# Inverting 32-row blocks by outer products, narrower filter tiles, and copies shared from chunk 11

**Profiler page.** The page is one execution under the profiler, slowest core; times in us unless marked ns, Lnnn a source line. Parts: engine busy times, 40 slices in busy tenths (PEclk is TensorE's granted clock), DMA queues, the critical chain, the costliest instruction groups (busy, mean ns, idle before and its releaser), DMA issues. The chain is left out here.

```text
span 1489.8 us, 24847 instructions
## 1 busy us (share of the span) xinstructions
PE 1292.6 (87%) x8361; PEld 980.0 (66%) x8361; DVE 955.9 (64%) x1701; ACT 675.6 (45%) x1233; POOL 540.7 (36%) x459
## 2 busy tenths in 40 slices
PE   3889646659999999948999999978999999999995
PEld 1444446648888888737787778865767777777553
DVE  4899749948999999934676666666622222222396
ACT  2655239947777777723333443321113332323223
POOL 3555600013555555533322233211324444444210
PEclk9999778879999999968999999998999999999997
DMA  4698697763333323402223322124011111121353
GB/s 94 156 238 233 198 247 190 191 187 93 100 91 93 95 81 92 127 8 70 72 89 103 103 65 64 48 72 130 15 57 61 64 62 63 64 64 61 106 172 129
DMA packets 147244, 158.19 MB, mean 106 GB/s; under 512 B 63408, under 2 KB 112144, under 8 KB 145616
## 3 DMA queue, kind: packets, MB, share of 16 engines
q1 hardware_dynamic: 134320, 123.63, 28.2%
q0 software_dynamic: 8224, 29.11, 7.7%
q10 hardware_dynamic: 4608, 4.20, 0.8%
HBM read 104.59 MB, written 42.86 MB: 99 GB/s over the span
## 5 line engine op out<-in xcount | busy, mean ns | idle before, releaser
L2642 DVE TENSOR_TENSOR hidden<-unit_psum,gate 128x352 f32<-128x352 f32 x71 | 37.3, 525 | 202.8 <-ACT gate L2605 202.8
L2023 POOL TENSOR_TENSOR scores<-scores,score_max 128x1024 f32<-128x1024 f32 x32 | 60.7, 1896 | 190.9 <-DVE score_max L1952 190.9
L534 PE MATMUL proj_psum<-filtered 128*128 128x512 f32 x192 | 92.3, 627 | 33.9 <-DMA filtered<-in_xT 26.6
L1877 ACT ACTIVATE scoresT<-mix_attend_psum 128x512 f32<-128x512 f32 x64 | 38.0, 598 | 177.6 <-PE mix_attend_psum L1771 177.6
L605 PE MATMUL proj_psum<-window,arena 128*128 128x128 f32 x512 | 75.0, 313 | 49.0 <-ACT filtered L724 25.3
L2419 POOL DMA_INDIRECT arena<-x_rows,token_of_slot x71 | 68.9, 970 | 121.0 <-PE unit_psum L2531 104.1
L724 ACT ACTIVATE filtered<-proj_psum 32x512 f32<-32x512 f32 x168 | 98.6, 587 | 30.5 <-PE proj_psum L605 26.5
L605 PEld LDWEIGHTS proj_psum<-window,arena 128*128 128x128 f32 x512 | 71.4, 226 | 52.5 <-issue 49.5
L2556 PE MATMUL unit_psum<-wd,hiddenT 128*128 (+1 forms) x426 | 104.0, 380 | 0.7 <-ACT hiddenT L2613 0.7
L753 DVE SCALAR_TENSOR_TENSOR filtered<-proj_psum,conv_taps,filtered 128x508 f32<-128x508 f32 (+1 forms) x144 | 95.0, 732 | 14.7 <-ACT filtered L652 14.7
L2537 PE MATMUL unit_psum<-wg,rowsT 128*128 x284 | 97.1, 465 | 0.6 <-ACT rowsT L2599 0.6
(11 more groups left out here) (285 smaller groups left out, 3189.5 us busy)
## 6 DMA issues: line engine op xcount, KB each, us to landing
arena<-in_fir SPq DMA_DIRECT2D x32, 384.0 KB, 4.1
neg_decay_blocks<-in_gw1s POOLq DMA_DIRECT2D x8, 1280.0 KB, 10.5
ndg<-filtered SPq DMA_DIRECT2D x8, 1024.0 KB, 6.0
arena<-ndg SPq DMA_DIRECT2D x16, 512.0 KB, 3.8
arena<-in_ctxT SPq DMA_DIRECT2D x16, 512.0 KB, 3.8
arena<-outs SPq DMA_DIRECT2D x32, 256.0 KB, 2.9
window<-value SPq DMA_DIRECT2D x32, 192.0 KB, 4.1
filtered<-in_xT SPq DMA_DIRECT2D x8, 512.0 KB, 7.3
```

Of the source, the lines that this page charges most:

```text
L534: mm = pe.matmul(psum[:, pair_bank(n, p, m % 2), :], wqkv[m // KD][:, k, (m % KD) * 128:(m % KD) * 128 + 128], xT[:, u, k, :], start=(k == ...
L2023: pool.tensor_tensor(sc[:, i % 2, t, :, :], sc[:, i % 2, t, :, :], wide(mx[:, t, :], [128, XH, L], 2), ALU.subtract).then_inc(shifted[t], 1)
```

**Old kernel.**

- time, median of 3 runs (lowest to highest): 1490.98 us (1488.46 to 1493.8)
- profiled execution: time, span in the trace: 1491.53 us, 1489.8 us
- busy over the span: PE, DVE, ACT, POOL: 1292.6, 955.9, 675.6, 540.7 us
- inversion on VectorE (L863, L867), first start to last end: 216.4 to 296.1 us
- matmuls of chunks 2, 11, 12, 13, 14, 15 begin: 211.1, 275.4, 282.8, 290.1, 297.4, 304.8 us
- VectorE's last copy out of PSUM ends: 314.4 us
- first instructions of the next stage: 317.6 us
- DMA in 240 to 250 us: share 0.75, 186 GB/s

**Task.**

```python
attn = jnp.where(strict, -(kb @ sw(k)), 0.0)          # strictly lower triangular, 32 x 32
T = jnp.linalg.inv(jnp.eye(chunk) - attn)             # 128 (batch, head) pairs x 4 blocks
u = T @ v
w = T @ kb
...
paths = jnp.stack([_dwconv(v, fir_s), _dwconv(v, fir_m), _dwconv(v, fir_l), delta_path, v], axis=3)   # 3, 15 and 64 taps
```

**Patch.** The inverse is built from the last column down: for column j, the solved row j is multiplied with the column of decays, an outer product that is added to the rows above j. Sums run by adds instead of reductions. The tile of taps of a channel is 96 columns instead of 128: its fourth group of 32 columns, which held zeros, is not loaded, and the matmul, still 128 columns wide, reads the first columns of the next channel's tile in its place (for the last channel of a half a zeroed strip). VectorE takes part of the copies in chunks 0, 1 and 11 to 15, eight of twelve in an odd chunk and four in an even one.

```diff
-        prod = arena(M, 0, 3 * 1024)
-        toep = arena(M, 3 * 1024, 2, TC, (NFIR + 1) * QUART)
+        prod = arena(M, 0, NC * CB * CB // 4)
+        TAPW = NFIR * QUART
+        toep = arena(M, 3 * 1024, 2, TC * TAPW + QUART)
...
-        SHARED_CHUNKS = {0, 1, NFC - 2, NFC - 1}
+        SHARED_CHUNKS = {0, 1, *range(11, NFC)}
...
-                eng.dma_start(toep[0:REACH, w, :, :].rearrange("p c n -> p (c n)"), M.fir_dram[2 * n + w]).then_inc(toep_in[w], 16)
+                eng.dma_start(toep[0:REACH, w, 0:TC * TAPW], M.fir_dram[2 * n + w]).then_inc(toep_in[w], 16)
...
-                        mm = pe.matmul(fir_psum[:, half_of(n), TC * w + c, :], toep[:, w, c, :],
+                        mm = pe.matmul(fir_psum[:, half_of(n), TC * w + c, :], toep[:, w, TAPW * c:TAPW * c + 128],
                                        window[:, u, :, TC * w + c, :], start=True, stop=True)
...
-            def solution_rows(i, part):
-
-                half = CB // 2
-                if i <= half:
-                    blocks, first, last_k = slice(2 * part, 2 * part + 2), 0, i
-                else:
-                    blocks, first, last_k = slice(0, NC), half * part, (half, i)[part]
-                count = (blocks.stop - blocks.start, last_k - first, i - first)
-                at = part * NC * half * CB
-                p = prod[:, at:at + count[0] * count[1] * count[2]].rearrange("p (c k j) -> p c k j", c=count[0], k=count[1])
-                return p, inv[:, blocks, first:last_k, first:i], wide(nd[:, blocks, i, first:i], [128, *count], 2), inv[:, blocks, first:last_k, i]
+            def spread(j, part):
+                blocks, solved = slice(2 * part, 2 * part + 2), slice(j, CB)
+                shape = [128, 2, j, CB - j]
+                at = part * NC // 2 * CB * CB // 4
+                p = prod[:, at:at + math.prod(shape[1:])].rearrange("p (c k i) -> p c k i", c=2, k=j)
+                return p, wide(inv[:, blocks, j, solved], shape, 2), wide(nd[:, blocks, j, 0:j], shape, 3), inv[:, blocks, 0:j, solved]
 
             dve.wait_ge(nd_in, 32)
-            for i in range(1, CB):
+            for j in range(CB - 1, 0, -1):
                 for part in range(2):
-                    if i == CB // 2 + 1:
-                        dve.wait_ge(inv_row[1 - part], i - 1)
-                    if i > 1:
-                        dve.wait_ge(inv_row[part], i - 1)
-                    p, solved, decays_of_row, row = solution_rows(i, part)
-                    dve.tensor_tensor(p, solved, decays_of_row, ALU.mult).then_inc(inv_mul[part], 1)
+                    p, row, decays_of_row, above = spread(j, part)
+                    if j < CB - 1:
+                        dve.wait_ge(inv_row[part], CB - 1 - j)
+                    dve.tensor_tensor(p, row, decays_of_row, ALU.mult).then_inc(inv_mul[part], 1)
                 for part in range(2):
-                    p, solved, decays_of_row, row = solution_rows(i, part)
-                    dve.wait_ge(inv_mul[part], i)
-                    dve.tensor_reduce(row, p, AX.X, ALU.add).then_inc(inv_row[part], 1)
+                    p, row, decays_of_row, above = spread(j, part)
+                    dve.wait_ge(inv_mul[part], CB - j)
+                    dve.tensor_tensor(above, above, p, ALU.add).then_inc(inv_row[part], 1)
...
-            pool.memset(toep[REACH:128, :, :, :], 0.0).then_inc(blank, 1)
+            pool.memset(toep[REACH:128, :, :], 0.0)
+            pool.memset(toep[0:REACH, :, TC * TAPW:TC * TAPW + QUART], 0.0).then_inc(blank, 1)
...
-    fir = np.zeros((REACH, len(FIRS) + 1, QUART, D), np.float32)
+    fir = np.zeros((REACH, len(FIRS), QUART, D), np.float32)
```

More of the change, by code:

```diff
@@ L2773 @@
                     fir[p, i, t, :] = f[name][:, taps - 1 - (t + HALF - p)]
-    fir = fir.reshape(REACH, (len(FIRS) + 1) * QUART, 2 * NFC, TC).transpose(2, 0, 3, 1).reshape(2 * NFC, REACH, TC * (len(FIRS) + 1) * QUART)
+    fir = fir.reshape(REACH, len(FIRS) * QUART, 2 * NFC, TC).transpose(2, 0, 3, 1).reshape(2 * NFC, REACH, TC * len(FIRS) * QUART)
     stat_scale = np.array([[1 / DV], [1 / DV], [1 / DV], [1.0]] * (H * NP), np.float32)
```

**Outcome.** New time over old: 0.9947, so faster.

The kernel after took 1482.43 us (median of 12 runs, 1479.63 to 1491.97) beside 1490.36 us for the kernel before (12 runs, 1486.21 to 1498.33): a ratio of 0.9947, 95% interval 0.9927 to 0.9967. Compared once more, later, it took 1485.96 us beside 1490.45 us: 0.9968 (0.9945 to 0.999).

A forecast was written before the change was run, and what follows sets the result against it. The prediction took ScalarE's copies out of PSUM, 7.3 us a chunk, to bound the filter stage. About 5 us from earlier sharing and perhaps 0.5 us at chunk 2 gave 1491 - 5.5 = 1485.5 us, range 1479 to 1490.5.

The forecast's parts named there:

- the forecast of 1485.5 us: Whole kernel: 1491 - 5.5 = 1485.5 us, range 1479 to 1490.5; faster 0.57, within 0.3% 0.35, slower 0.08.
- The inversion takes 55 us and ends near 271 us: VectorE in the filter stage: 43,648 elements at 1.25 ns take 55 us, ending near 271 us, not 296.
- The feared slower kernel: VectorE's inversion: half-rate products and adds take some 105 us, shared copies wait, kernel ends near 1516 us; slower 0.08.
- The faster inversion gains nothing by itself: Filter stage: no gain alone, because nobody waits for the inverse before the last filters are loaded.
- ScalarE lets go at chunk 11, and the tile loads then set the pace, 5.4 us a chunk: Late filter stage: VectorE takes 20 copies from ScalarE; chunks then wait for filter tiles, estimated 5.4 us each.
- the 5 forecast: Filter chunks 13 to 15: each gains some 1.5 to 2 us, about 5 us.
- The narrow tile is worth about 0.5 us a chunk behind the sharing, and 0.5 us at chunk 2: Filter tile loads: three quarters of the bytes, 5.4 instead of 5.9 us a chunk; perhaps 0.5 us more at chunk 2.
- The second figure: Start of chunk 2: the smaller tile saves perhaps 0.5 us more.
- The first figure: Chunks after ScalarE lets go: waiting for the filter tile takes 5.4 us a chunk instead of 5.9.
- The end of the stage, copies and reloads of the inverse alike, moves up by about 5 us: Filter stage end: inverse store (302.3 us) and its eight reloads (310.8 us) both move up by about 5 us.
- The later stages are unchanged, and the sum is 1485.5 us: After the filter stage: later stages are unchanged, so the kernel takes 1491 - 5.5 = 1485.5 us.
- The forecast gain of 5.5 us: Whole kernel: about 5 us from chunks 13 to 15 and perhaps 0.5 us at chunk 2, off 1491 us.

**Why the prediction was right, and where it was off.**

The main cause of the gain is the 20 copies that VectorE takes from ScalarE in chunks 11 to 13 of the filter stage. With these given back to ScalarE, new inversion and narrow tiles kept, the kernel took 1492.33 us, a ratio of 1.0003 (0.9984 to 1.0023) to the kernel before, against 0.9947 (0.9927 to 0.9967) and 0.9968 (0.9945 to 0.999) with them. The new inversion is needed for it: with the old one the kernel was slower than before (1.0057, interval 1.0025 to 1.0089), because TensorE waited 13.8 us for copies that VectorE could not make while it was inverting. The narrow tiles carry about half of it: with the old, wider tiles the stage, from the first matmul of chunk 2 to the start of the next stage, took 105.4 us, where it takes 103.4 and 103.9 us in two traces of the kernel after and 106.5 and 107.2 us in two of the kernel before.

Not all of the measured gain has this cause. Counted from the first matmul of chunk 1, the stage takes 124.2 us before and 120.5 us after (means of two traces each), 3.7 us less, a ratio of 0.9975. The second comparison agrees with that; the first shows more, and the rest of it lies in later stages, as the last point below says. That the forecast of 1485.5 us came so near is partly luck.

Point by point:

- *The inversion takes 55 us and ends near 271 us.* It took 54.2 us and ended at 271.5 us. Repeating an operand along the innermost axis, and adding into short strided rows, cost almost nothing extra: product and add of 512 elements last 688 and 689 ns each, the product of 512 elements in the kernel before 677 ns. The feared slower kernel, by products at half rate, did not come about (its 105 us should have been 109, twice 43,648 x 1.25 ns). The Trainium skill ("VectorE: DVE Perf Modes", the section on the fixed extra latency of SBUF-source ops) gives (N + 151)/0.96 ns for an fp32 tensor_tensor, 691 ns for 512 elements; the trace agrees, with 689 ns.
- *The faster inversion gains nothing by itself.* That holds for the inversion and the tiles together, which without the sharing gave 1.0003; the inversion was not run alone.
- *ScalarE lets go at chunk 11, and the tile loads then set the pace, 5.4 us a chunk.* The mechanism was right: from chunk 13 on the matmuls wait for tiles. The pace was 6.2, 6.2 and 5.2 us instead of 7.3, so the chunks 13 to 15 gained 4.4 us, near the 5 forecast. Chunk 12 itself ran at a granted clock of 0.68 over its 5.4 us, so that its 32 matmuls took 5.44 us and not the 3.81 of the last chunk, and each half of the tile of chunk 13 could be loaded only after the matmuls of that half. Behind chunk 13 the first half of the next tile landed 3.9 us after its issue, not in the usual 3.0.
- *The narrow tile is worth about 0.5 us a chunk behind the sharing, and 0.5 us at chunk 2.* The second figure was right for the matmuls: from the first of chunk 1 to the first of chunk 2 it is 16.7 to 16.9 us in five traces with narrow tiles and 17.3 to 17.6 us in three with wide ones. But the 32 matmuls of chunk 2 then took 5.98 us instead of 5.46, and ScalarE's first copy of that chunk starts 22.9 us after the first matmul of chunk 1 in both kernels, so this term brought nothing in the first pair of traces. The first figure was mis-sized. With wide tiles the chunks came 6.4, 7.2 and 6.7 us apart, 0.9 us more in the mean than with narrow ones, not 0.5.
- *The end of the stage, copies and reloads of the inverse alike, moves up by about 5 us.* This step failed. From chunk 2 to the end of the last copy the stage gained 3.9 us (103.3 to 99.4 us), to the next stage 3.1 us in the first pair of traces. The store of the inverses, behind the last tile load, moved only from 91.2 to 88.9 us after the start of chunk 2, and the reloads wait for its landing. So the last reload landed 2.7 us after VectorE's last copy (2.0 us before), and 4.0 us lay between that copy and the next stage (3.2 us before). When the store was issued as soon as the inverse was done, the reloads had landed ahead of the last copy and these 4.0 us fell to 1.1 us, which shows the chain; but the 2 MB then went ahead of the tiles of chunk 11 and TensorE waited 8.4 us for these, so the stage, with 105.2 us, was not shorter. The Trainium skill ("DMA: Bandwidth & Descriptors", Queues, rings and completion order) states that each DMA engine consumes a ring's descriptors in order, though a later one may finish its write before an earlier one; the trace agrees with the order: the store landed 8.3 us after its issue, and the tiles, issued 0.6 us behind it or later, 2.1 us or more after that.
- *The later stages are unchanged, and the sum is 1485.5 us.* Their code is, but their times in the traces are not: 1172.2 and 1167.5 us in two traces of the kernel before, 1165.0 and 1164.6 us in two of the kernel after. So behind the stage the traces differ by 2.5 to 7.6 us, 5.0 us in the mean. Of these, 2.5 us are lost in the kernel before where the next stage begins: TensorE's granted clock in its first 18 us was 0.64 before and 0.81 after, as it went back from 0.50 to 1.00 some 13.0 us into the stage and not 7.0 us. The rest lies behind the last load of the inverse in that next stage, 280 to 283 us into it, where one trace of the kernel before took 889.3 us and the other 884.6 us, as the kernel after did (884.6 and 884.3 us). With shared copies but an earlier store the clock was 0.64 again. That the change itself brings the better clock was not shown, and whether those 2.5 us belong to it stays open. The forecast gain of 5.5 us lies between the two measured ones, 7.9 and 4.5 us, by an end of the stage that was sized too high and a tail that it did not foresee.

**What to carry to other kernels.**

When work moves to another engine, ask first when that engine is free, and then which wait comes last once the first one is gone: here a shorter inversion and a smaller load gave nothing without the shared copies, the shared copies cost time without the shorter inversion, and all three together gave 0.3 to 0.5%. Follow the end of a stage to the transfer that the next stage waits for: a store issued last in a queue can give the gain back, and the same store issued early can hold up the loads behind it.

**What was not expected of the hardware.**

The same instructions took 1164.6 to 1172.2 us in eight traces, from the next stage to the end; the four traces with a granted clock of 0.64 in the first 18 us took 1167.5 to 1172.2 us, the four with 0.75 to 0.82 took 1164.6 to 1167.0 us. The part that goes with the clock at the start of the next stage is 2.5 us; the other differences, up to 5 us, arise more than 280 us into that stage, also between two traces of one kernel. A single pair of traces therefore misleads by several microseconds on a change of half a per cent; stretches of the filter stage itself repeated within 0.7 us.
